# Out-projection of an attention block: the product of the low halves regrouped, and one vector addition instead of two

**Profile.** The page is one execution under the profiler, slowest core; times in us unless marked ns, Lnnn a source line. Parts: engine busy times, 40 slices in busy tenths (PEclk is TensorE's granted clock), DMA queues, the critical chain, the costliest instruction groups (busy, mean ns, idle before and its releaser), DMA issues.

```text
span 1971.3 us, 35578 instructions
## 1 busy us (share of the span) xinstructions
PE 1868.5 (95%) x12177; PEld 1646.5 (84%) x12177; DVE 1415.8 (72%) x3066; ACT 915.2 (46%) x1853; POOL 734.8 (37%) x575
## 2 busy tenths in 40 slices
PE   6899999999999977889998999999999997999998
PEld 6788888888888866779887888899988986888887
DVE  4366677666776766777777778777777776778776
ACT  4334333343333345455565555655556543544443
POOL 0001011111101116455454454555455432565665
PEclk8799999999999987698899888888899987999999
DMA  4000010101010230000000000000000022111200
GB/s 159 1 25 25 25 37 24 35 24 37 24 35 24 76 97 0 1 9 17 17 17 16 8 16 16 16 14 10 16 16 16 11 61 87 33 33 33 64 12 22
DMA packets 60249, 59.50 MB, mean 30 GB/s; under 512 B 4152, under 2 KB 58768, under 8 KB 59664
## 3 DMA queue, kind: packets, MB, share of 16 engines
q1 hardware_dynamic: 60176, 58.55, 9.4%
HBM read 41.75 MB, written 16.78 MB: 30 GB/s over the span
## 4 chain that ended last, share of the span: by engine, by line
PE 78%; DVE 10%; ACT 6%; issue 4%; POOL 1%; DMA 1%; DVEq 0%; ACTq 0%; SPq 0%; POOLq 0%
PE b_proj L423 25%; PE b_score L423 21%; PE b_out L423 18%; PE b_pv L423 9%; PE b_pv L632 3%; ACT mask_rot L835 2%; DVE mask_rot L1356 2%; ACT qT L835 1%; PE b_misc L423 1%; ACT prob L946 1%; DVE qT L1354 1%; PE b_misc L501 1%; DVE summed L1322 1%; DVE half_sum L1321 1%; DVE rs_t L236 1%
## 5 line engine op out<-in xcount | busy, mean ns | idle before, releaser
L423 PE MATMUL b_proj<-hT,weights 128*128 128x256 f32 x3456 | 466.5, 298 | 7.8 <-ACT qT L835 6.2
L423 PEld LDWEIGHTS b_proj<-hT,weights 128*128 128x128 f32 x3456 | 454.2, 206 | 11.5 <-ACT qT L835 6.8
L423 PE MATMUL b_out<-weights,U 128*128 128x512 f32 (+1 forms) x2048 | 398.8, 348 | 4.8 <-DVE summed L1322 3.6
L423 PEld LDWEIGHTS b_out<-weights,U 128*128 128x128 f32 x2048 | 316.5, 191 | 80.3 <-issue 18.7
L423 PEld LDWEIGHTS b_score<-k_blocks,qT 128*128 128x128 f32 x2048 | 285.7, 223 | 32.6 <-issue 32.6
L1603 POOL TENSOR_TENSOR prob<-prob,sm 128x512 f32<-128x512 f32 x128 | 132.9, 1060 | 462.7 <-DVE sm L1292 423.3
L423 PE MATMUL b_score<-k_blocks,qT 128*128 128x64 f32 x2048 | 305.0, 312 | 0.0
L1628 POOL TENSOR_TENSOR qT<-qT,mask_rot 64x512 f32<-64x512 f32 x128 | 180.7, 1412 | 118.6 <-DVE mask_rot L1356 117.4
L1173 DVE TENSOR_TENSOR U<-b_pv,U 128x512 fp32r<-128x512 f32 x256 | 164.6, 685 | 83.3 <-ACT U L835 81.7
L835 ACT ACTIVATE U<-b_pv 128x512 fp32r<-128x512 f32 x256 | 139.4, 597 | 131.1 <-PE b_pv L423 130.2
L1287 DVE TENSOR_REDUCE sm<-prob 128x8 f32<-128x512 f32 x128 | 87.4, 683 | 126.7 <-ACT prob L946 126.3
(11 more groups left out here) (156 smaller groups left out, 2676.8 us busy)
## 6 DMA issues: line engine op xcount, KB each, us to landing
xin<-in_x_dram SPq DMA_DIRECT2D x16, 256.0 KB, 2.8
res<-in_x_dram SPq DMA_DIRECT2D x16, 256.0 KB, 2.6
x_scratch<-summed SPq DMA_DIRECT2D x32, 128.0 KB, 1.7
y_scratch<-ln_out SPq DMA_DIRECT2D x32, 128.0 KB, 1.9
xin<-y_scratch SPq DMA_DIRECT2D x16, 256.0 KB, 2.7
res<-y_scratch SPq DMA_DIRECT2D x16, 256.0 KB, 2.7
y_scratch<-summed SPq DMA_DIRECT2D x32, 128.0 KB, 1.8
k_blocks<-y_scratch SPq DMA_DIRECT2D x8, 512.0 KB, 4.8
```

The lines of the kernel that those rows point to most:

```text
L423: return nc.tensor.matmul(dst, lhsT, rhs, start=start, stop=stop, skip_group_check=True)
```

**Timings so far.**

| | before |
|---|---|
| median of 3 runs | 1972.89 us (1969.3 to 1977.65) |
| profiled execution | 1973.19 us |
| span of its profile | 1971.3 us |
| TensorE matmul busy | 1868.5 us, 95% of the span |
| TensorE weight load busy | 1646.5 us, 84% |
| VectorE busy | 1415.8 us, 72% |
| ScalarE busy | 915.2 us, 46% |
| GpSimd busy | 734.8 us, 37% |
| mean granted TensorE clock | 0.927 |
| chain that ended last | TensorE 78%, VectorE 10%, ScalarE 6% |

**Reference program.**

```python
x = x + xattn(layernorm(x), ctx, mask, Wq, Wk, Wv, Wo)      # 64 x 64 tokens of 256
# xattn:  out = attn @ v            (16 heads of 128)
#         return out @ Wo           (2048 -> 256)
x = x + ffn(layernorm(x), ...)
# ffn:    o = (attn @ v) @ wo       (16 heads of 128, 2048 -> 256)
#         x1 = res + o
#         return x1 + moe(rmsnorm(x1))
```

**Change tried.** The out-projection of each head becomes three matmuls of 256 columns into the first half of `b_out`, by the helper `mm3` that the other products use. The second half of the bank is no longer written. VectorE makes one addition per tile, `b_out` plus residual, and the buffer `half_sum` is gone. The links of the semaphore chain, and the count that the out-projection waits for, are one lower.

```diff
-TAIL_LINKS = {CROSS: 5 + RSQRT_LINKS, SELF: 2}
+TAIL_LINKS = {CROSS: 4 + RSQRT_LINKS, SELF: 1}
...
-        half_sum = sb("half_sum", [P, D])
...
                 if half == 0:
-                    need(pe, s["tail"], TAIL_LINKS[ph] * (n - 1) + 2 if type(n) is not int or n > 0 else 0)
+                    need(pe, s["tail"], TAIL_LINKS[ph] * (n - 1) + 1 if type(n) is not int or n > 0 else 0)
                 for i in range(NPAIR):
                     h = half * NPAIR + i
-                    mm(b_out[:], U[:, half, 0, i, :], W_o[:, h].rearrange("p l c -> p (l c)"),
-                       start=h == 0, stop=False)
-                    last = mm(b_out[:, 0:D], U[:, half, 1, i, :], W_o[:, h, 0, :], start=False, stop=h == H - 1)
+                    last = mm3(b_out[:, 0:D], lambda l: U[:, half, l, i, :], lambda l: W_o[:, h, l, :],
+                               first=h == 0, final=h == H - 1)
...
-                ch.link(tt(half_sum[:], b_out[:, 0:D], res[:, slot, t % GT, :], ALU.add))
-                total_ = tt(summed[:, t % 2, :], b_out[:, D:2 * D], half_sum[:], ALU.add)
+                total_ = tt(summed[:, t % 2, :], b_out[:, 0:D], res[:, slot, t % GT, :], ALU.add)
```

**Estimate beforehand.** It took TensorE to bound the kernel, with VectorE's additions on the path only in the cross-attention. TensorE's 9 to 15 us and VectorE's 5 us gave 14 to 20 us less: 1972.9 less 16, about 1957 us, range 1944 to 1973.

**After the run.** New time over old: 1.0129, so slower.

The changed kernel took 1996.65 us (1993.59 to 2000.84, median of 4 runs) against 1971.17 us before: ratio 1.0129, 95% interval 1.0104 to 1.0154. It is 25.5 us slower. The profiled execution took 2000.84 us, with a span of 1997.8 us; the mean granted clock is 0.927 in both profiles.

The account below looks back on a forecast made before the run.

Parts of the forecast that it names:

- the extra weight load and instruction hide: Out-projection on TensorE: the added load and instruction per head seem to cost no time, since the projections pay them too.
- A half of the out-projection: Eight heads on TensorE: 3.04 to 3.09 us becomes 2.90 to 2.95, so 9 to 15 us less over 128 halves.
- way to the other side: Whole-kernel projection mean: 405 ns a head against 389.5, 16 us more, about 1984 us; slower by over 0.5% had chance 0.09.
- VectorE's part: Cross-attention gap between halves, 1.06 us, shrinks to the 0.90 us of six products: 0.16 us a tile, some 5 us.
- counted nothing there: Self-attention: no gain was counted from dropping VectorE's additions.

**Why the prediction was wrong.**

The prediction was 1957 us, 16 us faster; the kernel became 25.5 us slower. It worked out its range from the length of matmuls and additions and took no account of the code.

**The main cause is that TensorE's loop in the self-attention became too long to stay loaded.** The prediction's step was that the extra weight load and instruction hide, because the projections pay them too. In TensorE's time they nearly do; as code they do not. Each turn of that loop, which holds four tiles, has 128 instructions more. In the changed kernel 46 packets of 16 KB of code were fetched between 1000 and 1590 us, where the kernel before fetched 2, and TensorE stood idle 1.9 to 2.3 us at each of five returns to the loop's start. Two edits show that this is the cause. With the loop written out, so that nothing jumps back, the changed kernel took 1978.19 us, 18.5 us less, while the kernel before gained nothing from the same edit (1969.97 us, ratio 0.9996). And the kernel before with 128 idle waits a turn, and no work added, took 1994.7 us, ratio 1.0128, with 47 such packets and five idle stretches.

The price of a return is more than its idle time. From one start of the first transposes to the next, a turn without the collisions told of below took 109.17 us before (1140.01 to 1249.18), 109.39 us in the changed kernel written out (1033.49 to 1142.88), and 113.26 us in the changed kernel with its loop (1032.59 to 1145.85): 3.9 us more than written out, where the idle time of a return is 1.9 to 2.3 us. This turn has the slow work of one return at its start and the idle time of the next at its end. The granted clock falls to 1.2 GHz at the turn's start even in the kernel before, for 10.2 us in which TensorE is always busy. In the changed kernel the slow stretch is 13.6 us, the last 1.15 us of the idle time and 12.45 us of work:

```profile
1144.70:1158.30 13.60, 12.45 (x53) 11.16 (x54) 11.72 (x31) 1.48 (x3) 3.85 (x3) 0.50 0.01 2
```

The extra 2.25 us of work at half speed cost 1.1 us; with 2.31 us idle this return makes 3.4. Over the six turns the changed kernel took 685.90 us with its loop and 665.59 us written out. One more collision, of 3.1 us, is among these 20.3 us; the other 17 us are the five returns.

The Trainium skill, "Advanced Engine Details and Errata", section "ISA Cache", gives TensorE 128 KB for instructions, in lines of 16 KB or 256 instructions; the Trainium skill, "Runtime: NRT & Kernel Launch", section "Instruction fetch mechanics", says that a taken jump whose target lies outside the current window of two pages must wait for a transfer. The packets of 16 KB and the idle time right after the jump agree. The window of two pages does not: the shorter turn, 1557 TensorE instructions in the trace, is longer than that and came back with 2 packets in 590 us. Nor does the size decide the case: by those figures I estimate the longer turn, 1684 instructions in the trace (792 matmuls with a weight load each and 100 others), at some 105 KB, less than 128 KB, and yet code was fetched in every turn, about nine packets each. Where between the two lengths the limit lies was not tried.

**A half of the out-projection did not get shorter.** The prediction took 120.8 to 123.1 ns a product from the projections, hence 2.90 to 2.95 us for the three-product form of a half (eight heads, 24 products), and 9 to 15 us less in all. (Its two rows of 3.04 and 3.09 us less 2.90 to 2.95 give 0.09 to 0.19 us a half, not the 0.07 to 0.12 it wrote.) Measured: 3.07 us, 128 ns a product, where the two-product form took 3.01 to 3.04 us in most halves; the whole group went from 398.8 to 405.9 us of busy time, 7.1 us more. The sign of this term was wrong. On the way of the kernel it cost less than that: a turn of the self-attention without a collision, eight halves, became 0.2 us longer (109.39 against 109.17 us). In the same profile 48 products of the projections still took 5.79 us, 120.6 ns each; why the out-projection's cost 7 ns more was not found. The prediction's way to the other side, 1984 us, had this term at 16 us and for a different reason (the projections' mean with the clock's dips): the right side by a wrong mechanism.

**VectorE's part had the right mechanism, and did not reach the total.** The prediction counted on 0.16 us a tile in the cross-attention, some 5 us, from the gap between the halves falling from 1.06 to 0.90 us. The gap did fall to 0.90 us, but only in every second tile had VectorE set it. With three products and the loop written out, four tiles at 2.4 GHz took 78.89 us with two additions and 78.33 us with one, 0.14 us a tile or 4.5 us over 32; the whole time was 1985.91 against 1978.19 us, 7.7 us apart. Against the kernel before, the change itself left 0.5 us of gain at the start of the self-attention's tiles.

**What the self-attention does when timing shifts was not in the sum at all.** The prediction counted nothing there. In the changed kernel a chain of short VectorE operations met GpSimd's turning of a pair of heads, ended late and let TensorE wait, a collision, in four groups of two tiles after 900 us; in the profile of before in one. Written out, a turn with such a collision took 112.48 us against 109.39 us, 3.1 us more; three more are some 9 us. With the one addition as the only change to the kernel before, every group from 1264 us on collided and the time was 1997.74 us; yet with three products and the loop written out the number of collisions after 900 us was three with one addition and three with two, against one with two products. So the parts of the change do not add up, and the count of collisions seems to hang on when TensorE ends, which no run tested by itself. In all traces the groups that collided are those at whose start the granted clock did not fall; what decides whether it falls stays open.

The sum, over the loop's six turns in one profiled execution of each kernel: 17 us of returns, some 9 us of collisions and about 1 us of longer products are 27 us, against 27.4 us measured there. The rest of the profiled execution came out 0.9 us shorter, which gives the 26.5 us between the two spans.

**What to carry to other kernels.**

Before lengthening the body of a hardware loop, look at the code it holds and at the queue that loads instructions: if the packets come again in each turn, the loop no longer stays loaded, and every return costs idle time and then work at a slow clock, here some 3.4 us of a turn of 109 us. Writing the loop out, or keeping the body short, is a cheap test. In a kernel whose engines run in step, price a change by its turn of the loop, not by its instruction, and look for places where short operations of VectorE meet long ones of GpSimd.

**What the runs showed of the hardware.**

- A loop of TensorE that returned without fetching code (2 packets of 16 KB in 590 us, 1557 instructions a turn) fetched about nine packets a turn once it was 128 instructions longer, even if these were waits long fulfilled. Five returns then cost some 17 us, 3.7 to 3.9 us in the two turns of 109 us without a collision. The cross-attention's loop, 1314 instructions a turn after the change, fetched nothing between 250 and 630 us.
- VectorE's operations on 8 elements went from 0.17 us to between 1.1 and 1.3 us while GpSimd worked, four of them in a chain that went from 2.96 to 6.98 us. The Trainium skill, "SBUF — State Buffer", section "Terms", says that the two engines share a pair of ports that one holds for a whole instruction; the trace agrees, as the delayed operations end with GpSimd's of 1.28 us.
- A fall of the granted clock went with the shorter time. With one addition alone, a turn whose two groups had 10.2 us at 1.2 GHz took 109.1 us, though two batches of scores in each took 3.1 to 3.7 us instead of 2.00 us; a turn whose two groups did not, and collided, took 116.0 us.
